# Routing operands and mixed expert sums of VectorE placed in PSUM in an eight-core attention and expert kernel

## The chip, the cores and the metric

The kernel runs on the eight cores of one Trainium2 chip, each with one of eight independent sequences; nothing passes between cores. A core has TensorE (PE: matmuls from SBUF into PSUM), VectorE (DVE), ScalarE (ACT), GpSimd (POOL) and SyncE (SP), which here issues all transfers. Engines run their own instruction lists in order and wait for each other through semaphores. The metric is device time in microseconds of the slowest core. A change of 0.5% of it is 0.7 us.

## The reference

For every sequence of 256 rows of 128 numbers:

```
x = x + cross_attention(layernorm(x), ctx, mask)        # 16 heads of 8
h = layernorm(x)
logits = h @ router_w                                    # 4 experts
topk_vals, topk_idx = top_k(logits, 2)
weights = sum(one_hot(topk_idx) * softmax(topk_vals))    # 0 for the two experts not chosen
for each expert e:                                       # hidden size 2730
    hidden = silu(h @ gate_w[e] + gate_b[e]) * (h @ up_w[e] + up_b[e])
    out_e = hidden @ down_w[e] + down_b[e]
x = x + sum over e of weights[e] * out_e
```

All four experts are computed for all rows; the weights then leave two of them. Everything is float32.

## The kernel before

**Stages.** A core first does the attention (0 to about 36 us), then the experts (about 36 to 136 us). Every large float32 product of the experts is made of three matmuls: each operand is split into a rounded high part and the rest (whi and wlo for weights, xhi and xlo for rows, hhi and hlo for hidden values), and the product of the two low parts is left out.

**Steps.** The experts run in 44 steps, 11 per expert. Step m takes a pair of 128-wide blocks of the hidden size; the last step of an expert is shorter. A step's work, by engine, in the order in which each engine runs it:

- SP loads the pair's gate, up and down weights (wraw, 384 KB) into a ring of six. The load of step m waits until POOL has finished step m - 6.
- ACT: silu of the gate product (L394, gact), hhi of step m - 1 (L410), the copy whi of the weights of step m + 3 (L416).
- POOL: wlo = wraw - whi (L281), 128x768 elements, both inputs and the output in SBUF. This runs back to back or nearly so.
- DVE: `top_two(m)` (the routing, only in steps 0 to 9), `hidden(m)` (L664, twice: (up + bias) * gact, from PSUM and SBUF into PSUM), `hidden_low(m - 1)` (L681: hlo = hidden - hhi), and in four places `mix(e)`.
- PE: six gate matmuls (L895, L896, L898), six up matmuls on the same lines, and six down matmuls of step m - 3 (L915, L916, L922). The up products of step m need a free one of three PSUM banks, so they wait until DVE has finished hlo of step m - 3. In the code this is `need(pe, s_hlo, m - UP_RING + 1)`.

So DVE's routing stands in DVE's queue ahead of the hidden values of its own step and of the low part of the step before.

**Routing.** PE's `route()` puts the logits into PSUM bank 7 (`misc`) behind step 2. `top_two` reduces them (step 3), compares every expert with every other one (step 4: cge and cgt, 32 numbers per partition), counts ranks (step 5), takes the two largest logits and their difference (step 6, L626 to L632). POOL turns the difference into an exponential (L298). Step 9 (L636 to L645) makes the weights mixw. PE transposes them behind its step 11's gate and up products (`transpose_shares`), ACT copies them out, and SP stores them to DRAM and loads them back spread over all partitions (mixb, 512 KB). SP does both ahead of the weight load of step 20.

**Mixing.** `mix(e)` multiplies the finished sum of an expert by its weights (L690: mixed) and adds it to acc (L696). For the first three experts it runs in DVE's steps 19, 25 and 36, for the last one at the very end. Two PSUM banks, `down_bank`, take the experts' sums in turn. PE starts an expert's sum in a bank when the mix of the expert two before has read it.

Of the kernel before, what the change touches and what calls it, by code (L numbers as in the profile page):

```python
# [7 lines left out]
AX = mybir.AxisListType  # L8
# [4 lines left out]
P = 128  # L13
# [40 lines left out]
def program(nc, x, ctxT, mask, wts, wo_heads, bv, bo, consts, wpair, wlast, biases, dbT, router, shares, out):  # L54
    ctx = ExitStack()
    with ctx:
# [43 lines left out]
        acc = sb("acc", [P, S])  # L100
        mixed = sb("mixed", [P, S])
        rw, rsplit = sb("rw", [P, E]), sb("rsplit", [P, 2, E], F32R)
        lg = sb("lg", [P, QT, E])
        cge, cgt = sb("cge", [P, QT, E, E]), sb("cgt", [P, QT, E, E])
        rank, wexp = sb("rank", [P, QT, E]), sb("wexp", [P, QT, E])
        ltop, wsum = sb("ltop", [P, QT]), sb("wsum", [P, QT])
        share, second = sb("share", [P, QT]), sb("second", [P, QT])
# [127 lines left out]
        def _(pool):  # L235
# [58 lines left out]
            for m in range(AHEAD, STEPS):  # L294
                if m == AHEAD + 7:

                    pool.wait_ge(s_top2, 11)
# [139 lines left out]
        def _(dve):  # L437
# [160 lines left out]
            def top_two(m):  # L598


                if m == 0:
                    dve.wait_ge(s_ffnc, 48)
                    dve.tensor_copy(rsplit[:, 0, :], rw[:, :]).then_inc(s_rsplit, 1)
                    dve.wait_ge(s_rsplit, 1)
                    dve.tensor_tensor(rsplit[:, 1, :], rw[:, :], rsplit[:, 0, :].bitcast(F32),
                                      ALU.subtract).then_inc(s_rsplit, 1)
                elif m == 3:
                    dve.wait_ge(s_rt, 1)
                    logits = logit_bank[:, 0:QT * 2 * E].rearrange("p (t h e) -> p t e h", h=2, e=E)
                    dve.tensor_reduce(lg[:, :, :], logits, AX.X, ALU.add).then_inc(s_top2, 1)  # L610
                elif m == 4:
                    dve.wait_ge(s_top2, 1)
                    dve.tensor_tensor(cge[:, :, :, :], other, own, ALU.is_ge).then_inc(s_top2, 1)
                    dve.tensor_tensor(cgt[:, :, :, :], other, own, ALU.is_gt).then_inc(s_top2, 1)
                    dve.tensor_reduce(ltop[:, :], lg[:, :, :], AX.X, ALU.max).then_inc(s_top2, 1)
                elif m == 5:
                    dve.wait_ge(s_top2, 4)
                    dve.tensor_tensor(cge[:, :, :, :], cge[:, :, :, :], before, ALU.mult).then_inc(s_top2, 1)
                    dve.tensor_tensor(cgt[:, :, :, :], cgt[:, :, :, :], after, ALU.mult).then_inc(s_top2, 1)
                    dve.wait_ge(s_top2, 6)  # L620
                    dve.tensor_tensor(cge[:, :, :, :], cge[:, :, :, :], cgt[:, :, :, :], ALU.add).then_inc(s_top2, 1)
                    dve.wait_ge(s_top2, 7)
                    dve.tensor_reduce(rank[:, :, :], cge[:, :, :, :], AX.X, ALU.add).then_inc(s_top2, 1)
                elif m == 6:
                    dve.wait_ge(s_top2, 8)
                    dve.scalar_tensor_tensor(out=lg[:, :, :], in0=rank[:, :, :], scalar=1.5, in1=lg[:, :, :],  # L626
                                             op0=ALU.is_lt, op1=ALU.mult).then_inc(s_top2, 1)
                    dve.wait_ge(s_top2, 9)
                    dve.tensor_reduce(wsum[:, :], lg[:, :, :], AX.X, ALU.add).then_inc(s_top2, 1)
                    dve.wait_ge(s_top2, 10)  # L630

                    dve.scalar_tensor_tensor(out=share[:, :], in0=ltop[:, :], scalar=-2.0, in1=wsum[:, :],  # L632
                                             op0=ALU.mult, op1=ALU.add).then_inc(s_top2, 1)
                elif m == 9:
                    dve.wait_ge(s_rexp, 1)
                    dve.scalar_tensor_tensor(out=wexp[:, :, :], in0=rank[:, :, :], scalar=0.5,  # L636
                                             in1=second[:, :].unsqueeze(2).to_broadcast([P, QT, E]),
                                             op0=ALU.is_lt, op1=ALU.max).then_inc(s_top2, 1)
                    dve.tensor_scalar(wsum[:, :], second[:, :], 1.0, None, ALU.add).then_inc(s_top2, 1)
                    dve.wait_ge(s_top2, 13)  # L640
                    dve.reciprocal(share[:, :], wsum[:, :]).then_inc(s_top2, 1)
                    dve.scalar_tensor_tensor(out=rank[:, :, :], in0=rank[:, :, :], scalar=1.5, in1=wexp[:, :, :],
                                             op0=ALU.is_lt, op1=ALU.mult).then_inc(s_top2, 1)
                    dve.wait_ge(s_top2, 15)
                    dve.tensor_tensor(mixw[:, :, :], rank[:, :, :], share[:, :].unsqueeze(2).to_broadcast([P, QT, E]),  # L645
                                      ALU.mult).then_inc(s_top2, 1)
# [37 lines left out]
            def mix(e):  # L684

                dve.wait_ge(s_down, PAIRS * (e + 1))
                dve.wait_ge(s_mixb, 16)
                need(dve, s_add, e)
                by_tile = lambda v: v.rearrange("p (t n) -> p t n", t=QT)
# [21 lines left out]
        def _(pe):  # L711
# [177 lines left out]
            def transpose_shares():  # L889
                pe.wait_ge(s_top2, 16)  # L890
                pe.transpose(mix_bank[0:QT * E, 0:P], mixw[:, :, :].rearrange("p t e -> p (t e)"), ident).then_inc(s_mixt, 1)
# [8 lines left out]
            def down(m):  # L900
# [141 lines left out]
```

## Time and profile before

| | us |
|---|---|
| measured time, median of 3 runs | 140.53 |
| lowest and highest run | 140.01 and 140.56 |
| span of the profiled execution (its slowest core, core 3) | 138.8 |
| spans of the eight cores | 136.8 to 138.8 |
| PE busy | 127.7 (92%) |
| ACT busy | 115.3 (83%) |
| DVE busy | 108.0 (78%) |
| POOL busy | 99.6 (72%) |

The profiled execution's own time is given as its span, from the first to the last instruction of the slowest core. The measured time is 1.7 us more than that. Busy time of PE is modelled, and a matmul that is listed as 0.28 us long starts 0.12 us behind the one before it, so the starts tell more than the lengths.

### The profile page before, as it was taken

The page shows a single profiled execution, that of the slowest core. Times are in us where ns is not written, and L with a number is a line of the kernel's source. Part 1 is how long each engine was busy: PE and PEld are TensorE (multiplying, and loading weights), DVE is VectorE, ACT ScalarE, POOL GpSimd, SP SyncE. Part 2 cuts the span into 40 slices and gives each one's busy share as a digit, 9 for nine tenths or more (in the row PEclk, how much of TensorE's full clock was granted, in tenths as well). Part 3 has the DMA queues.
Part 4 walks back from the last instruction along what each step waited for, and adds up shares of the span by engine and source line. Part 5 has one row for each costly group of instructions (what it writes and reads, how often), then busy time and mean ns, then how long its engine had stood idle before and what let it go on. Part 6 is the DMA issues. An engine that isn't in the chain of part 4 may idle for free.

```text
span 138.8 us, 3209 instructions; the slowest of 8 cores (136.8 to 138.8 us)
## 1 busy us (share of the span) xinstructions
PE 127.7 (92%) x1095; PEld 119.4 (86%) x1095; DVE 108.0 (78%) x284; ACT 115.3 (83%) x250; POOL 99.6 (72%) x74
## 2 busy tenths in 40 slices
PE   7399599999799999958999999999999999999990
PEld 5277488887499989958999999999999999999980
DVE  1369999995637999999566869978976877997782
ACT  4358999986389989939699999999999999999550
POOL 3436699992238988965788897899797899889200
PEclk9999999999999999996899999999999999999999
DMA  4839930433003567573479766757656767300001
GB/s 57 186 58 279 314 150 0 112 115 120 0 5 113 116 213 194 161 211 116 115 159 316 209 165 200 214 142 197 187 171 205 196 166 214 101 0 0 5 0 38
DMA packets 8800, 19.14 MB, mean 138 GB/s; under 512 B 1224, under 2 KB 3024, under 8 KB 8784
## 3 DMA queue, kind: packets, MB, share of 16 engines
q1 hardware_dynamic: 8784, 18.94, 48.6%
q8 instruction: 9, 0.15, 0.5%
q14 instruction: 7, 0.06, 0.1%
HBM read 18.80 MB, written 0.14 MB: 136 GB/s over the span
## 4 chain that ended last, share of the span: by engine, by line
PE 70%; DVE 13%; ACT 7%; issue 3%; DMA 3%; POOL 1%; SPq 0%; DVEq 0%; ACTq 0%
PE bank L895 12%; PE bank L896 12%; PE bank L898 12%; PE bank L922 6%; PE bank L916 6%; PE bank L915 6%; PE bank L776 5%; PE bank L792 3%; ACT gact L394 3%; DMA w<-in_wts 3%; PE bank L764 2%; DVE hlo L681 2%; DVE bank L664 2%; PE bank L714 2%; ACT whi L416 2%
## 5 line engine op out<-in xcount | busy, mean ns | idle before, releaser
L281 POOL TENSOR_TENSOR wlo<-wraw,whi 128x768 fp32r<-128x768 f32 (+1 forms) x44 | 80.9, 1840 | 17.0 <-ACT whi L416 15.8
L895 PE MATMUL bank<-xhi,whi 128*128 128x256 f32 x172 | 49.5, 288 | 2.4 <-DVE hlo L681 2.0
L664 DVE SCALAR_TENSOR_TENSOR bank<-bank,wbias,gact 128x256 f32<-128x256 f32 x84 | 37.2, 487 | 17.9 <-ACT gact L394 16.4
L896 PE MATMUL bank<-xhi,wlo 128*128 128x256 f32 x172 | 48.9, 284 | 0.0
L898 PE MATMUL bank<-xlo,whi 128*128 128x256 f32 x172 | 48.6, 283 | 0.0
L394 ACT ACTIVATE gact<-bank,wbias 128x256 f32<-128x256 f32 x88 | 37.1, 479 | 5.4 <-PE bank L898 4.4
L895 PEld LDWEIGHTS bank<-xhi,whi 128*128 128x128 f32 x172 | 33.0, 192 | 3.2 <-DVE hlo L681 2.4
L416 ACT ACTIVATE whi<-wraw 128x768 fp32r<-128x768 f32 (+1 forms) x41 | 34.7, 847 | 0.0
L898 PEld LDWEIGHTS bank<-xlo,whi 128*128 128x128 f32 x172 | 33.0, 192 | 0.0
L896 PEld LDWEIGHTS bank<-xhi,wlo 128*128 128x128 f32 x172 | 32.9, 191 | 0.0
L681 DVE TENSOR_TENSOR hlo<-bank,hhi 128x512 fp32r<-128x512 f32 x40 | 27.3, 683 | 0.2
L410 ACT ACTIVATE hhi<-bank 128x512 fp32r<-128x512 f32 x40 | 24.2, 604 | 3.2 <-DVE bank L664 2.6
L915 PE MATMUL bank<-hhi,whi 128*128 128x256 f32 x84 | 22.3, 286 | 0.0
L916 PE MATMUL bank<-hhi,wlo 128*128 128x256 f32 x84 | 22.3, 285 | 0.0
L922 PE MATMUL bank<-hlo,whi 128*128 128x256 f32 x84 | 17.5, 287 | 0.1
L916 PEld LDWEIGHTS bank<-hhi,wlo 128*128 128x128 f32 x84 | 16.2, 193 | 0.0
L915 PEld LDWEIGHTS bank<-hhi,whi 128*128 128x128 f32 x84 | 16.2, 193 | 0.0
L922 PEld LDWEIGHTS bank<-hlo,whi 128*128 128x128 f32 x84 | 13.4, 194 | 0.3 <-DVE hlo L681 0.3
L339 ACT ACTIVATE prob<-bank,negtop 128x256 f32<-128x256 f32 x32 | 13.3, 502 | 0.0
L516 DVE CUSTOM_DVE_ANT_0 bank<-bank,maskb 128x256 f32<-128x256 f32 x32 | 12.7, 453 | 0.0
L193 POOL TENSOR_TENSOR qhead<-qkpack,cst 128x512 fp32r<-128x512 f32 x7 | 7.1, 1043 | 4.8 <-DVE qkpack L461 4.8
L776 PE MATMUL bank<-cst,prob 128*128 128x128 f32 x64 | 9.5, 274 | 0.0
(121 smaller groups left out, 142.5 us busy)
## 6 DMA issues: line engine op xcount, KB each, us to landing
wraw<-in_wpair SPq DMA_DIRECT2D x40, 384.0 KB, 4.0
wraw<-in_wlast SPq DMA_DIRECT2D x4, 320.0 KB, 3.6
mixb<-shares SPq DMA_DIRECT2D x1, 512.0 KB, 4.8
mask_sb<-in_mask SPq DMA_DIRECT2D x2, 128.0 KB, 3.8
x<-in_x SPq DMA_DIRECT2D x1, 128.0 KB, 2.3
w<-in_wts SPq DMA_DIRECT2D x1, 128.0 KB, 4.2
ctx_sb<-in_ctxT SPq DMA_DIRECT2D x1, 128.0 KB, 4.1
w<-in_wts SPq DMA_DIRECT2D x2, 64.0 KB, 5.8
```

What stands on the lines that cost most here:

```text
L281: pool.tensor_tensor(lo[:, 0:w], raw[:, 0:w], hi[:, 0:w].bitcast(F32), ALU.subtract).then_inc(s_w, 1)
L394: ins = act.activation(gact[m % 2][0:rows, c * S:(c + 1) * S], gate_bank[m % 2][0:rows, c * S:(c + 1) * S], ACT.Silu, bias=wbias[0:rows, e ...
L410: act.activation(hhi[m % HID_RING][:, :], up_bank[m % UP_RING][:, :], ACT.Copy).then_inc(s_hhi, 1)
L416: act.activation(whi[m % SPLIT_RING][:, 0:w], wraw[m % RAW_RING][:, 0:w], ACT.Copy).then_inc(s_wha, 1)
L664: ins = dve.scalar_tensor_tensor(out=dst, in0=src, scalar=bias, in1=gate, op0=ALU.add, op1=ALU.mult)
L681: dve.tensor_tensor(hlo[m % HID_RING][:, :], up_bank[m % UP_RING][:, :], hhi[m % HID_RING][:, :].bitcast(F32), ALU.subtract).then_inc(s_hl ...
L895: pe.matmul(dst, hi, xhi[:, :], start=True, stop=False)
L896: pe.matmul(dst, lo, xhi[:, :], start=False, stop=False)
L898: return pe.matmul(dst, hi, xlo[:, :], start=False, stop=True)
L915: pe.matmul(dst, hi[:, at[c]], high[c], start=(pair, c) == (0, 0), stop=False)
L916: pe.matmul(dst, lo[:, at[c]], high[c], start=False, stop=False)
L922: ins = pe.matmul(dst, hi[:, at[c]], low[c], start=False, stop=False)
```

## The change

Three things change on VectorE, and one wait on TensorE.

- In `top_two`, copies of small values are put into unused columns of PSUM bank 7 (columns 64 to 189, behind the logits). Each operation that had two tensor inputs in SBUF now has one of them in PSUM. Two further reductions are needed, since lg and rank are wanted in SBUF and in PSUM (L618 and L632 of the changed kernel). The semaphore counts move up by one or two for that.
- In `mix`, the product goes back into its own PSUM bank (`summed`) instead of the SBUF tile mixed, and the addition to acc reads it there.
- A `down` bank is thus free only when the addition is done, so PE waits for s_add in place of s_mix before an expert's first down matmul.

No instruction changes its place; POOL's operations stay as they are, with both inputs in SBUF.

```diff
+        def routing(at, *shape):
+            names = " ".join("tef"[:len(shape)])
+            n = math.prod(shape)
+            kept = misc[:, at:at + n]
+            return kept.rearrange(f"p ({names}) -> p {names}", **dict(zip("tef", shape))) if len(shape) > 1 else kept
+
+        lg_ps, cge_ps, cgt_ps = routing(64, QT, E), routing(96, QT, E, E), routing(128, QT, E, E)
+        rank_ps, chosen_ps, wexp_ps = routing(160, QT, E), routing(168, QT, E), routing(176, QT, E)
+        wsum_ps, both_ps = routing(184, QT), routing(188, QT)
...
-            other = lg[:, :, :].unsqueeze(2).to_broadcast([P, QT, E, E])
+            other = lg_ps.unsqueeze(2).to_broadcast([P, QT, E, E])
...
                     dve.tensor_reduce(lg[:, :, :], logits, AX.X, ALU.add).then_inc(s_top2, 1)
+                    dve.tensor_reduce(lg_ps, logits, AX.X, ALU.add).then_inc(s_top2, 1)
                 elif m == 4:
-                    dve.wait_ge(s_top2, 1)
-                    dve.tensor_tensor(cge[:, :, :, :], other, own, ALU.is_ge).then_inc(s_top2, 1)
-                    dve.tensor_tensor(cgt[:, :, :, :], other, own, ALU.is_gt).then_inc(s_top2, 1)
+                    dve.wait_ge(s_top2, 2)
+                    dve.tensor_tensor(cge_ps, other, own, ALU.is_ge).then_inc(s_top2, 1)
+                    dve.tensor_tensor(cgt_ps, other, own, ALU.is_gt).then_inc(s_top2, 1)
                     dve.tensor_reduce(ltop[:, :], lg[:, :, :], AX.X, ALU.max).then_inc(s_top2, 1)
                 elif m == 5:
...
+                    dve.tensor_tensor(cge[:, :, :, :], cge_ps, before, ALU.mult).then_inc(s_top2, 1)
+                    dve.tensor_tensor(cgt_ps, cgt_ps, after, ALU.mult).then_inc(s_top2, 1)
                     dve.wait_ge(s_top2, 7)
+                    dve.tensor_tensor(cge[:, :, :, :], cgt_ps, cge[:, :, :, :], ALU.add).then_inc(s_top2, 1)
+                    dve.wait_ge(s_top2, 8)
                     dve.tensor_reduce(rank[:, :, :], cge[:, :, :, :], AX.X, ALU.add).then_inc(s_top2, 1)
+                    dve.tensor_reduce(rank_ps, cge[:, :, :, :], AX.X, ALU.add).then_inc(s_top2, 1)
                 elif m == 6:
-                    dve.wait_ge(s_top2, 8)
-                    dve.scalar_tensor_tensor(out=lg[:, :, :], in0=rank[:, :, :], scalar=1.5, in1=lg[:, :, :],
+                    dve.wait_ge(s_top2, 10)
+                    dve.scalar_tensor_tensor(out=chosen_ps, in0=rank_ps, scalar=1.5, in1=lg[:, :, :],
                                              op0=ALU.is_lt, op1=ALU.mult).then_inc(s_top2, 1)
...
                 elif m == 9:
                     dve.wait_ge(s_rexp, 1)
-                    dve.scalar_tensor_tensor(out=wexp[:, :, :], in0=rank[:, :, :], scalar=0.5,
+                    dve.scalar_tensor_tensor(out=wexp_ps, in0=rank_ps, scalar=0.5,
                                              in1=second[:, :].unsqueeze(2).to_broadcast([P, QT, E]),
                                              op0=ALU.is_lt, op1=ALU.max).then_inc(s_top2, 1)
-                    dve.tensor_scalar(wsum[:, :], second[:, :], 1.0, None, ALU.add).then_inc(s_top2, 1)
-                    dve.wait_ge(s_top2, 13)
-                    dve.reciprocal(share[:, :], wsum[:, :]).then_inc(s_top2, 1)
-                    dve.scalar_tensor_tensor(out=rank[:, :, :], in0=rank[:, :, :], scalar=1.5, in1=wexp[:, :, :],
+                    dve.tensor_scalar(wsum_ps, second[:, :], 1.0, None, ALU.add).then_inc(s_top2, 1)
+                    dve.wait_ge(s_top2, 15)
+                    dve.reciprocal(share[:, :], wsum_ps).then_inc(s_top2, 1)
+                    dve.scalar_tensor_tensor(out=chosen_ps, in0=rank[:, :, :], scalar=1.5, in1=wexp_ps,
                                              op0=ALU.is_lt, op1=ALU.mult).then_inc(s_top2, 1)
...
-                dve.scalar_tensor_tensor(out=by_tile(mixed[:, :]), in0=by_tile(down_bank[e % 2][:, 0:S]),
-                                         scalar=db_sb[:, e:e + 1], in1=mixb[:, :, e, :],
+                summed = down_bank[e % 2][:, 0:S]
+                by_tile = summed.rearrange("p (t n) -> p t n", t=QT)
+                dve.scalar_tensor_tensor(out=by_tile, in0=by_tile, scalar=db_sb[:, e:e + 1], in1=mixb[:, :, e, :],
                                          op0=ALU.add, op1=ALU.mult).then_inc(s_mix, 1)
...
-                dve.tensor_tensor(acc[:, :], acc[:, :], mixed[:, :], ALU.add).then_inc(s_add, 1)
+                dve.tensor_tensor(acc[:, :], summed, acc[:, :], ALU.add).then_inc(s_add, 1)
...
                 if pair == 0:
-                    need(pe, s_mix, e - 1)
+                    need(pe, s_add, e - 1)
```

## Rows read from the trace of the kernel before

**Rows 1.** Timeline of VectorE, core 3, step 9: start, length in us, engine, line
```profile
57.60 1.68 DVE L636 SCALAR_TENSOR_TENSOR wexp<-rank,second 128x8 f32<-128x8 f32 x1
...
59.48 1.74 DVE L642 SCALAR_TENSOR_TENSOR rank<-rank,wexp 128x8 f32<-128x8 f32 x1
61.25 0.17 DVE L645 TENSOR_TENSOR mixw<-rank,share 128x8 f32<-128x8 f32 x1
61.34 0.88 DVE L664 SCALAR_TENSOR_TENSOR bank<-bank,wbias,gact 128x256 f32<-128x256 f32 x2
62.13 0.68 DVE L681 TENSOR_TENSOR hlo<-bank,hhi 128x512 fp32r<-128x512 f32 x1
```
**Rows 2.** Timeline of TensorE, core 3; idle time before it and releaser in brackets
```profile
46.96 0.28 PE L895 MATMUL bank<-xhi,whi 128*128 128x256 f32 x1
...
49.09 0.28 PE L895 MATMUL bank<-xhi,whi 128*128 128x256 f32 x1
...
56.24 0.28 PE L895 MATMUL bank<-xhi,whi 128*128 128x256 f32 x1
...
60.74 0.28 PE L898 MATMUL bank<-xlo,whi 128*128 128x256 f32 x1
62.87 0.39 PE L895 MATMUL bank<-xhi,whi 128*128 128x256 f32 x1 [1.85 <-DVE hlo L681]
```
**Rows 3.** Busy time by stretch, core 3: PE, PEld, DVE, ACT, POOL, granted clock, DMA
```profile
60.00:62.00 2.00, 1.02 (x9) 0.81 (x7) 1.97 (x4) 0.11 (x1) 1.19 (x1) 1.00 0.75 181
64.00:66.00 2.00, 2.00 (x11) 2.00 (x11) 1.95 (x5) 1.82 (x6) 1.81 (x2) 0.50 0.04 17
100.00:120.00 20.00, 20.00 (x171) 20.00 (x170) 15.38 (x33) 19.51 (x41) 17.59 (x11) 1.00 0.67 192
```
**Rows 4.** Timeline of GpSimd, core 3, two of its 44 subtractions
```profile
48.56 1.84 POOL L281 TENSOR_TENSOR wlo<-wraw,whi 128x768 fp32r<-128x768 f32 x1
...
59.35 1.84 POOL L281 TENSOR_TENSOR wlo<-wraw,whi 128x768 fp32r<-128x768 f32 x1
```
**Rows 5.** VectorE's groups by line and shape, core 3: busy us, mean ns, idle before
```profile
L664 DVE SCALAR_TENSOR_TENSOR bank<-bank,wbias,gact 128x256 f32<-128x256 f32 x84 | 37.2, 487 | 17.9 <-ACT gact L394 16.4 <-PE bank L898 1.5
...
L690 DVE SCALAR_TENSOR_TENSOR mixed<-bank,db_sb,mixb 128x256 f32<-128x256 f32 x4 | 1.9, 479 | 0.6 <-PE bank L927 0.6
...
L613 DVE TENSOR_TENSOR cge<-lg 128x32 f32<-128x32 f32 x1 | 1.7, 1714 | 0.0
...
L674 DVE TENSOR_TENSOR hlo<-bank,hhi 128x256 fp32r<-128x256 f32 x4 | 1.7, 415 | 0.0
...
L626 DVE SCALAR_TENSOR_TENSOR lg<-rank,lg 128x8 f32<-128x8 f32 x1 | 0.6, 557 | 0.0
L618 DVE TENSOR_TENSOR cge<-cge,cst 128x32 f32<-128x32 f32 x1 | 0.5, 460 | 0.0
```
**Rows 6.** The instructions of line L696, core 3: shortest, median, longest in ns
```profile
L696 DVE TENSOR_TENSOR acc<-acc,mixed x4: 426/1428/1433, 84.6 to 136.2; 128x256 f32<-128x256 f32 x4
```
**Rows 7.** Core 0's first gate matmul and last mix, from its timeline
```profile
37.12 0.39 PE L895 MATMUL bank<-xhi,whi 128*128 128x256 f32 x1 [0.37 <-ACT xhi L359]
...
133.69 0.48 DVE L690 SCALAR_TENSOR_TENSOR mixed<-bank,db_sb,mixb 128x256 f32<-128x256 f32 x1 [0.60 <-PE bank L927]
```
**Rows 8.** The same two instructions on core 3
```profile
37.58 0.39 PE L895 MATMUL bank<-xhi,whi 128*128 128x256 f32 x1 [0.37 <-ACT xhi L359]
...
135.68 0.48 DVE L690 SCALAR_TENSOR_TENSOR mixed<-bank,db_sb,mixb 128x256 f32<-128x256 f32 x1 [0.59 <-PE bank L927]
```
**Rows 9.** Cores: span from first to last instruction, mean granted TensorE clock
```profile
core 1: 137.9 us, clock 0.995
```
**Rows 10.** Core 1: SP's load of step 20, a wait of ScalarE, a wait of TensorE
```profile
69.61 0.43 SPq L228 DMA_DIRECT2D wraw<-in_wpair  x1
...
ACT whi L416 <- DMA wraw<-in_wpair: 1.0, 1, 1.0
...
86.61 0.39 PE L895 MATMUL bank<-xhi,whi 128*128 128x256 f32 x1 [0.35 <-DVE hlo L681]
```

More of the change, by code:

```diff
@@ L1 @@
+import math
 from contextlib import ExitStack
@@ L100, in program @@
         acc = sb("acc", [P, S])
-        mixed = sb("mixed", [P, S])
         rw, rsplit = sb("rw", [P, E]), sb("rsplit", [P, 2, E], F32R)
[L103 to L106, printed above, removed]
+        lg, cge = sb("lg", [P, QT, E]), sb("cge", [P, QT, E, E])
+        rank, ltop = sb("rank", [P, QT, E]), sb("ltop", [P, QT])
         share, second = sb("share", [P, QT]), sb("second", [P, QT])
@@ L295, in _ @@
                 if m == AHEAD + 7:
-                    pool.wait_ge(s_top2, 11)
+                    pool.wait_ge(s_top2, 13)
                     pool.tensor_tensor(second[:, :], euler[:, :], share[:, :], ALU.pow).then_inc(s_rexp, 1)
@@ L615, in top_two @@
+                    dve.tensor_tensor(cge_ps, other, own, ALU.is_ge).then_inc(s_top2, 1)
+                    dve.tensor_tensor(cgt_ps, other, own, ALU.is_gt).then_inc(s_top2, 1)
                     dve.tensor_reduce(ltop[:, :], lg[:, :, :], AX.X, ALU.max).then_inc(s_top2, 1)
                 elif m == 5:
-                    dve.wait_ge(s_top2, 4)
-                    dve.tensor_tensor(cge[:, :, :, :], cge[:, :, :, :], before, ALU.mult).then_inc(s_top2, 1)
-                    dve.tensor_tensor(cgt[:, :, :, :], cgt[:, :, :, :], after, ALU.mult).then_inc(s_top2, 1)
@@ L620, in top_two @@
-                    dve.wait_ge(s_top2, 6)
-                    dve.tensor_tensor(cge[:, :, :, :], cge[:, :, :, :], cgt[:, :, :, :], ALU.add).then_inc(s_top2, 1)
+                    dve.wait_ge(s_top2, 5)
+                    dve.tensor_tensor(cge[:, :, :, :], cge_ps, before, ALU.mult).then_inc(s_top2, 1)
+                    dve.tensor_tensor(cgt_ps, cgt_ps, after, ALU.mult).then_inc(s_top2, 1)
                     dve.wait_ge(s_top2, 7)
+                    dve.tensor_tensor(cge[:, :, :, :], cgt_ps, cge[:, :, :, :], ALU.add).then_inc(s_top2, 1)
@@ L627, in top_two @@
                                              op0=ALU.is_lt, op1=ALU.mult).then_inc(s_top2, 1)
[L628 to L632, printed above, removed]
+                    dve.wait_ge(s_top2, 11)
+                    dve.tensor_reduce(both_ps, chosen_ps, AX.X, ALU.add).then_inc(s_top2, 1)
@@ L633, in top_two @@
+                    dve.wait_ge(s_top2, 12)
+                    dve.scalar_tensor_tensor(out=share[:, :], in0=ltop[:, :], scalar=-2.0, in1=both_ps,
                                              op0=ALU.mult, op1=ALU.add).then_inc(s_top2, 1)
@@ L635, in top_two @@
                     dve.wait_ge(s_rexp, 1)
[L636 removed]
+                    dve.scalar_tensor_tensor(out=wexp_ps, in0=rank_ps, scalar=0.5,
                                              in1=second[:, :].unsqueeze(2).to_broadcast([P, QT, E]),
                                              op0=ALU.is_lt, op1=ALU.max).then_inc(s_top2, 1)
[L639 to L642 removed]
+                    dve.tensor_scalar(wsum_ps, second[:, :], 1.0, None, ALU.add).then_inc(s_top2, 1)
+                    dve.wait_ge(s_top2, 15)
+                    dve.reciprocal(share[:, :], wsum_ps).then_inc(s_top2, 1)
+                    dve.scalar_tensor_tensor(out=chosen_ps, in0=rank[:, :, :], scalar=1.5, in1=wexp_ps,
                                              op0=ALU.is_lt, op1=ALU.mult).then_inc(s_top2, 1)
[L644 to L645 removed]
+                    dve.wait_ge(s_top2, 17)
+                    dve.tensor_tensor(mixw[:, :, :], chosen_ps, share[:, :].unsqueeze(2).to_broadcast([P, QT, E]),
                                       ALU.mult).then_inc(s_top2, 1)
@@ L889, in transpose_shares @@
             def transpose_shares():
-                pe.wait_ge(s_top2, 16)
+                pe.wait_ge(s_top2, 18)
                 pe.transpose(mix_bank[0:QT * E, 0:P], mixw[:, :, :].rearrange("p t e -> p (t e)"), ident).then_inc(s_mixt, 1)
```

1 line of the change is left out of this document (removed).

## The prediction

> **What bounds the kernel now.** I read the busy time by stretch first. From 100 to 120 us PE is busy all 20 us, at the full granted clock of 2.4 GHz, with 171 recorded matmuls, while DVE has 4.6 us idle [rows 3]. There PE sets the pace, and a microsecond taken from DVE is worth nothing. Between 60 and 62 us it is the other way round: DVE is busy 1.97 of 2 us, PE 1.02, and ACT 0.11 [rows 3]. So the second thing to read is PE's timeline there. A matmul starts at 60.74, the next one only at 62.87, and its releaser is DVE's hlo, L681 [rows 2]. PE's idle time is DVE's doing in this one place.
>
> The third view is DVE's own timeline of step 9. Ahead of the hlo that PE wants stand two routing operations of 8 elements, L636 with 1.68 us and L642 with 1.74 us, while L645 with as many elements takes 0.17 [rows 1]. What the slow ones do is seen beside POOL's timeline: L642 begins at 59.48 and ends at 61.22, and POOL's subtraction runs from 59.35 to 61.19 [rows 1, 4]. L613, from 46.80, is followed by POOL's next subtraction at 48.56 [rows 4], after 1.71 us of its own [rows 5]. They waited for POOL. The form of the operation decides: 84 of L664, with one tensor input in PSUM and one in SBUF, average 487 ns for 256 elements, L690 and L674 with PSUM and SBUF in and SBUF out 479 and 415 [rows 5], all beside a POOL that works most of the time. L696, with both inputs in SBUF, takes 426 ns at the end, where POOL has finished, and 1428 otherwise [rows 6]. So two tensor inputs in SBUF wait for a POOL operation under way; one in PSUM removes the wait, and an output in SBUF does no harm.
>
> Last, the clock. After the pause the granted clock of core 3 is 0.50, that is 1.2 GHz, over all of 64 to 66 us [rows 3]. Cores 0 and 1 had a pause as long and no such drop. From the first gate matmul to the last mix core 0 takes 133.69 - 37.12 = 96.57 us [rows 7], core 3 takes 135.68 - 37.58 = 98.10 [rows 8]. The drop costs 1.53 us.
>
> **The change part by part.** *Step 9.* The routing takes 61.34 - 57.60 = 3.74 us [rows 1]. Without the waits L636 and L642 fall to L645's 0.17: 3.74 - 1.51 - 1.57 = 0.66 us. DVE's hlo, and with it PE's release at 62.87, could come 3.08 us earlier, at 59.79. PE asked at 60.86 (60.74 plus the 0.12 between starts), so all of the pause goes: 62.87 - 60.86 = 2.01 us, and the first matmul after a pause follows 0.10 slower than in the stream. **2.1 us.**
>
> *Steps 4 to 6.* A step of PE takes 49.09 - 46.96 = 2.13 us in the stream [rows 2]. Three steps later PE should be at 55.48, and is at 56.24 [rows 2]: it has lost 0.76 us in three small waits for hlo. The causes are L613 (1.71), L618 (0.46) and L626 (0.56) against some 0.18 for a small operation that does not wait: 1.53, 0.28 and 0.38 us, 2.2 us of DVE in all [rows 5]. Two added reductions give back 0.2 to 0.4. What is left, 1.8 us or more, is over twice the 0.76. **0.75 us.**
>
> *The clock.* The drop is seen only behind the pause. With no pause from step 3 on I expect none. **1.5 us** on core 3, nothing on cores 0 and 1.
>
> *The price of PSUM.* Fifteen small operations now read or write PSUM. Rows bound this: 415 to 487 ns with PSUM [rows 5] against 426 without [rows 6] for 256 elements, so -0.01 to +0.06 us each, at most 0.9 us of DVE spread over steps 3 to 9. I take 0.02. It lies under PE's work as long as hlo is early enough; in step 9 that is 60.86 - 59.79 = 1.07 us if DVE comes no earlier to step 9, and 0.32 if PE also comes 0.75 earlier to it. The five operations there need 0.3 at most, so even then the cover holds.
>
> The Trainium skill, in "VectorE: DVE Perf Modes", section on the TRN2 errata, speaks against the change: it charges a VectorE operation that reads PSUM 120 cycles of fixed cost, against 58 from SBUF, at 0.96 GHz. By that, an estimate from this page, each moved operation costs 0.065 us more, hidden in the routing but not in the last addition, and the sum would be 136.3 instead of 136.2; the two rows with 415 and 426 do not show it.
>
> *One form that no row shows.* L639 becomes a scalar addition from SBUF into PSUM. If this form still waited for POOL, it would wait up to L613's 1.53 us, hlo would come at 61.3, and about 0.5 to 1.2 us of the pause would stay. At 0.16 to 0.17 us its neighbours give the other end, and I take that: its output takes no second input from SBUF.
>
> *Mixing.* L696 falls from 1.43 to about 0.42 us in three places. They lie where PE is never idle on core 3, so nothing follows. At the end both operations are on the path: L690 goes from 479 towards L664's 487, L696 from 426 towards L674's 415 [rows 5, 6]. That is zero within 0.07. POOL too is no longer held up; it waits for ACT anyway.
>
> *The new wait.* PE's first down matmul of the third expert waits for the addition behind mix 0, which DVE does in step 19; PE comes to it in step 25. For the fourth expert it is steps 25 and 36. Six steps of 2.13 us cover an operation of 0.43. Cost zero; without that cover it would be 0.43 us, twice.
>
> **The sum.** Core 3: 2.1 + 0.75 + 1.5 = 4.35 us, span 138.8 to about 134.4. Core 1 has span 137.9 [rows 9] and no drop in that place, so it gains 2.85 and would end at 135.05. But it has another pause, 0.35 us at 86.61, behind a wait of ACT for weights and a mix in DVE [rows 10]; with the mix 1.0 us shorter I expect this to go, with some 0.1 to either side: 134.6. So the slowest core ends at 134.4 to 135.05, 3.75 to 4.4 less than before. The median of the runs stands 1.7 us above the span, and I keep that. 140.53 - 4.3 = **136.2 us**.
>
> **The rivals.** *(A) The supply becomes the bound.* PE asks for step 11's weights at 59.40 instead of 60.15, and POOL starts its third subtraction of that stretch at 59.35 [rows 4], just when the second, for step 11, is done. That is no margin if POOL stays where it is; but POOL waits for ACT, and ACT for DVE, so it moves forward as well. Worse is the load of mixb. SP holds the weights of step 20 behind it. On core 1, which ran at the full clock, they were asked for at 69.61 and cost ACT 1.0 us [rows 10]. All cores would now be as fast as core 1 there, and reach the same memory together. Price 0.4 to 1.2 us: 136.6 to 137.4, in the middle 137.0. For it: core 1. Against: core 0 kept the same pace with no pause behind its own. Chance 14%.
>
> *(B) The clock drops all the same,* later or on another core, since its cause may not be the pause alone (two cores had the pause without it). Then 1.5 us come back: 137.7. Chance 8%.
>
> *(C) It does not do what it says:* the wait is for POOL whatever the place of the operand, or the scalar addition into PSUM keeps it. All of it kept: 140.5, or 140.7 with the added reductions. Rows 5 speak against it with 84 operations that never waited. Chance 4%; a part kept (137 to 138) 3%, which I count with B.
>
> *(D) Slower.* The weights of step 20 come so late that PE stands still at step 20 on the slowest core, and the clock drops behind that. It takes a pause of over 4.3 - 1.5 = 2.8 us to end above 140.53. POOL's lead over PE, some 1.5 us, comes on top, so the weights would have to be some 4.3 us late; 1.0 is what core 1 shows. With a pause of 3.5 us the time is 136.2 + 3.5 + 1.5 = 141.2. Chance 3%.
>
> **How the numbers follow.** Forecast (136.2, with its own ends 135.7 and 136.7 from the two cores and the price of PSUM) 68%, A 14%, B with the part kept 11%, C 4%, D 3%. Faster by over 0.5% (0.7 us, about what a measurement can tell) are the forecast, A and B: 93%. Within 0.5% is C: 4%. Slower: 3%. A range from 135.4 to 137.8 takes in the forecast, A and nearly all of B; beyond lie C, D and a little of B.
>
> **What would show it.** Right: in DVE's groups no routing operation above 0.3 us, and L696's successor near 0.42 four times; no pause of PE behind DVE's hlo between 48 and 64 us; a granted clock of 1.00 from 38 us to the end on all cores; 93.7 to 94.4 us from the first gate matmul to the last mix. A is shown by ACT waiting for wraw near step 20 and PE idle behind it; B by a stretch at 0.50; C by routing operations that still end when POOL does. The forecast is wrong if PE loses time to something else once DVE is early, or if the 84 operations of L664 owe their freedom to something other than the operand in PSUM.

## The result and the profile after

| | before | after |
|---|---|---|
| measured time, median of 4 runs each, us | 140.46 | 136.75 |
| lowest and highest, us | 140.01 and 140.56 | 136.33 and 136.88 |
| ratio after to before, 95% interval | | 0.9741 (0.9722 to 0.9761) |
| profiled execution: its time and the span of its slowest core, us | span 138.8 (core 3) | 136.88, span 135.0 (core 4) |

The change saves 3.71 us. The forecast was 136.2, so it was 0.55 us too low: inside its range, and just above the forecast's own ends of 135.7 and 136.7. The first lines of the page after, with the busy shares and the granted clock in 40 slices:

```profile
span 135.0 us, 3211 instructions; the slowest of 8 cores (132.2 to 135.0 us)
...
PE 126.6 (94%) x1095; PEld 118.8 (88%) x1095; DVE 100.6 (74%) x286; ACT 114.3 (85%) x250; POOL 99.6 (74%) x74
...
PEclk9999999999999999999999999999999999999999
```

VectorE has 7.4 us less to do (108.0 before), and no slice shows a lowered clock. The routing's operations are now all short. VectorE's groups by line and shape on core 4, from 36 us on (busy us, mean ns, idle before them); the columns are those of [rows 5]:

```profile
L673 DVE SCALAR_TENSOR_TENSOR bank<-bank,wbias,gact 128x256 f32<-128x256 f32 x84 | 37.3, 488 | 21.9 <-ACT gact L402 21.9
...
L700 DVE SCALAR_TENSOR_TENSOR bank<-bank,db_sb,mixb 128x256 f32<-128x256 f32 x4 | 1.9, 485 | 0.6 <-PE bank L936 0.6
L705 DVE TENSOR_TENSOR acc<-bank,acc 128x256 f32<-128x256 f32 x4 | 1.7, 424 | 0.1
...
L627 DVE TENSOR_TENSOR bank<-bank,cst 128x32 f32<-128x32 f32 x1 | 0.2, 193 | 0.0
...
L621 DVE TENSOR_TENSOR bank<-bank,lg 128x32 f32<-128x32 f32 x1 | 0.2, 189 | 0.0
```

L627 is the longest routing operation. L621 does what L613 did in 1714 ns [rows 5]. The addition, L705, takes 424 ns four times; its forerunner took 1428 in the median [rows 6]. In step 9 (VectorE's timeline, core 4, beside [rows 1]) five operations take 57.37 - 56.69 = 0.68 us in place of 3.74:

```profile
56.69 0.17 DVE L645 SCALAR_TENSOR_TENSOR bank<-bank,second 128x8 f32<-128x8 f32 x1
56.76 0.15 DVE L648 TENSOR_SCALAR bank<-second 128x2 f32<-128x2 f32 x1
...
57.04 0.15 DVE L651 SCALAR_TENSOR_TENSOR bank<-rank,bank 128x8 f32<-128x8 f32 x1
57.23 0.17 DVE L654 TENSOR_TENSOR mixw<-bank,share 128x8 f32<-128x8 f32 x1
57.37 0.88 DVE L673 SCALAR_TENSOR_TENSOR bank<-bank,wbias,gact 128x256 f32<-128x256 f32 x2
```

What is left to explain is the missing half microsecond. The waits of core 4 from 36 us on (in total, times, longest) have no wait of PE for hlo any more, but two new ones:

```profile
ACT whi L424 <- DMA wraw<-in_wpair: 1.8, 1, 1.8
...
PE bank L904 <- POOL wlo L289: 0.3, 1, 0.3
```

The chain of core 4 that ends in this wait of PE, in order of time (start, us, what):

```profile
62.92 3.63 DMA shares<-mixT
...
66.57 0.35 SPq L230
...
66.96 9.29 DMA wraw<-in_wpair
...
76.27 0.86 ACT whi L424
...
77.20 1.86 POOL wlo L289
...
79.10 0.38 PE bank L904
```

The store of the shares takes 3.63 us, SP then issues the load of mixb (L230), and only behind it, at 66.96, the load of the weights of step 20. Those land 9.29 us later. ACT has waited 1.8 us for them, POOL's subtraction follows, and PE stands still ahead of the first gate matmul of the step. The wait is listed as 0.3 us, but PE's starts show more: steps 19 and 20 take 0.53 us longer on core 4 than on core 0 (81.32 - 76.51 = 4.81 against 80.34 - 76.06 = 4.28). That is rival A of the prediction, on the core that ends last.

Its price is read from the experts' length, from the first gate matmul to the last mix, as in [rows 7, 8]. First core 4, then core 0 (one fence each, from their timelines):

```profile
37.53 0.38 PE L904 MATMUL bank<-xhi,whi 128*128 128x256 f32 x1 [0.37 <-ACT xhi L367]
...
131.96 0.49 DVE L700 SCALAR_TENSOR_TENSOR bank<-bank,db_sb,mixb 128x256 f32<-128x256 f32 x1 [0.60 <-PE bank L936]
```
```profile
37.10 0.38 PE L904 MATMUL bank<-xhi,whi 128*128 128x256 f32 x1 [0.37 <-ACT xhi L367]
...
131.01 0.49 DVE L700 SCALAR_TENSOR_TENSOR bank<-bank,db_sb,mixb 128x256 f32<-128x256 f32 x1 [0.59 <-PE bank L936]
```

Core 4 takes 94.43 us, core 0 takes 93.91. Read in the same way, core 6 takes 94.38 and the other five 93.84 to 93.91. ACT waited 1.7 and 1.8 us for weights on cores 6 and 4, 1.0 us on cores 1 and 3, not at all on the rest. So weights that are 1.0 us late cost nothing, and weights that are 1.8 us late cost 0.5.

### The profile page after: what moved, and what is told of

Read it like the earlier page. It is cut to its first block, busy times and chain, and to the rows that moved or that the text cites. A ratio compares the mean times of both kernels' runs of the same rounds, so it can differ in the third digit from the quotient of the medians.

```text
span 135.0 us, 3211 instructions; the slowest of 8 cores (132.2 to 135.0 us)
## 1 busy us (share of the span) xinstructions
PE 126.6 (94%) x1095; PEld 118.8 (88%) x1095; DVE 100.6 (74%) x286; ACT 114.3 (85%) x250; POOL 99.6 (74%) x74
## 4 chain that ended last, share of the span: by engine, by line
PE 71%; DMA 12%; DVE 5%; POOL 4%; ACT 3%; issue 2%; SPq 1%; ACTq 0%; DVEq 0%
PE bank L904 12%; PE bank L907 12%; PE bank L905 12%; DMA wraw<-in_wpair 7%; PE bank L931 6%; PE bank L924 5%; PE bank L925 5%; PE bank L785 5%; PE bank L801 3%; PE bank L723 3%; POOL wlo L289 3%; PE bank L773 3%; DMA shares<-mixT 3%; DMA ctx_sb<-in_ctxT 2%; DVE bank L524 2%
## 5 line engine op out<-in xcount | busy, mean ns | idle before, releaser
L904 PE MATMUL bank<-xhi,whi 128*128 128x256 f32 x172 | 48.8, 284 | 0.7 <-ACT xhi L367 0.4
L905 PE MATMUL bank<-xhi,wlo 128*128 128x256 f32 x172 | 48.3, 281 | 0.0
L402 ACT ACTIVATE gact<-bank,wbias 128x256 f32<-128x256 f32 x88 | 37.6, 491 | 4.1 <-PE bank L907 3.0
L424 ACT ACTIVATE whi<-wraw 128x768 fp32r<-128x768 f32 (+1 forms) x41 | 35.5, 866 | 1.8 <-DMA wraw<-in_wpair 1.8
L904 PEld LDWEIGHTS bank<-xhi,whi 128*128 128x128 f32 x172 | 32.4, 188 | 1.1 <-ACT xhi L367 0.6
L905 PEld LDWEIGHTS bank<-xhi,wlo 128*128 128x128 f32 x172 | 32.3, 188 | 0.0
L418 ACT ACTIVATE hhi<-bank 128x512 fp32r<-128x512 f32 x40 | 24.8, 620 | 0.0
(123 smaller groups left out, 136.6 us busy)
```

The source lines that it names most:

```text
L402: ins = act.activation(gact[m % 2][0:rows, c * S:(c + 1) * S], gate_bank[m % 2][0:rows, c * S:(c + 1) * S], ACT.Silu, bias=wbias[0:rows, e ...
L418: act.activation(hhi[m % HID_RING][:, :], up_bank[m % UP_RING][:, :], ACT.Copy).then_inc(s_hhi, 1)
L424: act.activation(whi[m % SPLIT_RING][:, 0:w], wraw[m % RAW_RING][:, 0:w], ACT.Copy).then_inc(s_wha, 1)
L904: pe.matmul(dst, hi, xhi[:, :], start=True, stop=False)
L905: pe.matmul(dst, lo, xhi[:, :], start=False, stop=False)
```

## The experiments

**Two kinds of chip.** The runs below fell on four chips. On two of them (the runs e and f) the kernel before took 144.58 us (25 runs) and 144.23 us (23 runs), and the granted clock fell from 1.00 to 0.81 between 44 and 48 us. It was 0.81 on all cores from 48 to 56 us, and 0.81 to 0.93 in longer stretches from there to 120 us. They are called chips at 0.81 here. On the third (g) the kernel before took 140.38 us, as in the result. On the fourth (h) it took 145.37. So measured times are compared only within one chip; the experts' lengths are compared between chips too, where the granted clock is 1.00. What the clock hides on a chip at 0.81 is read from its traces. The changed kernel itself was run only for the result; the runs e1, f1 and f3 come nearest to it on the chips at 0.81.

**The routing alone** (e1): the new `top_two`, the old mix.

```diff
+                dve.scalar_tensor_tensor(out=by_tile(mixed[:, :]), in0=by_tile(down_bank[e % 2][:, 0:S]),
...
+                dve.tensor_tensor(acc[:, :], acc[:, :], mixed[:, :], ALU.add).then_inc(s_add, 1)
```

> The changed routing with the old mix (mixed in SBUF, L696 with two SBUF inputs again). Theory (the routing's waits are the whole gain): 136.7 to 137.1 us; the three additions of 1.43 us come back, and only on a core whose weights of step 20 are late may they add up to 0.4 us of pause behind mix 0. Rival (the mix carries a good part of the gain): 138 us or more.

**The mix alone** (e2): the old `top_two`, the new mix.

```diff
+                dve.tensor_tensor(acc[:, :], summed, acc[:, :], ALU.add).then_inc(s_add, 1)
...
+                    need(pe, s_add, e - 1)
```

> The old routing with the changed mix. Theory: 140.4 us, within 0.3 of the kernel before; additions of 0.42 us in all four places, PE's pause of 1.85 us in step 11 and the stretch at 1.2 GHz behind it unchanged. Rival (the mix carries a good part of the gain): 139 us or less.

Measured: e1 144.83 us, without a ratio, and e2 144.73, ratio 1.001 (0.997 to 1.005). Both were expected to show a time at the full clock, and neither could, since PE at 0.81 never waited for hlo behind step 9's routing, not even with the old routing of e2. Busy time by stretch of e2, core 2 (PE, PEld, DVE, ACT, POOL, granted clock, DMA):

```profile
36.00:46.00 10.00, 9.14 (x73) 8.74 (x74) 5.79 (x17) 8.21 (x21) 5.44 (x4) 1.00 0.20 48
48.00:56.00 8.00, 8.00 (x62) 8.00 (x61) 7.80 (x22) 7.19 (x16) 6.85 (x6) 0.81 0.68 192
56.00:66.00 10.00, 10.00 (x78) 9.98 (x77) 8.69 (x20) 9.08 (x21) 8.59 (x5) 0.83 0.68 179
100.00:120.00 20.00, 20.00 (x152) 20.00 (x152) 13.48 (x28) 17.53 (x35) 15.39 (x9) 0.81 0.57 172
```

PE does 152 matmuls in 20 us, against 171 at 1.00 [rows 3], and is busy throughout 56 to 66 us. The operations themselves split as expected. In e2 the routing's first comparison and step 9's first operation still wait, and the addition doesn't (VectorE's groups of e2):

```profile
L612 DVE TENSOR_TENSOR cge<-lg 128x32 f32<-128x32 f32 x1 | 1.7, 1704 | 0.0
L695 DVE TENSOR_TENSOR acc<-bank,acc 128x256 f32<-128x256 f32 x4 | 1.7, 425 | 0.1
L635 DVE SCALAR_TENSOR_TENSOR wexp<-rank,second 128x8 f32<-128x8 f32 x1 | 1.7, 1667 | 0.0
```

In e1 it is the other way round: no routing operation is above 0.19 us, and the addition is slow (VectorE's groups of e1):

```profile
L706 DVE TENSOR_TENSOR acc<-acc,mixed 128x256 f32<-128x256 f32 x4 | 4.7, 1168 | 0.1
```

**The two slow operations of step 9 alone** (e3): the kernel before, with an operand of L636 and L642 in PSUM, and the scalar addition left in SBUF.

```diff
+                    dve.scalar_tensor_tensor(out=wexp_ps, in0=rank_ps, scalar=0.5,
...
                     dve.tensor_scalar(wsum[:, :], second[:, :], 1.0, None, ALU.add).then_inc(s_top2, 1)
...
+                    dve.scalar_tensor_tensor(out=rank[:, :, :], in0=rank[:, :, :], scalar=1.5, in1=wexp_ps,
```

> Of the kernel before only L636 and L642 of step 9 get an operand in PSUM (one more reduction in step 5 for it); steps 4 to 6 and the mix are as before. Theory: the long pause and the clock drop go, the three small waits of PE in steps 6 to 8 (0.75 us) stay: 140.5 - 2.1 - 1.5 + 0.2 to 0.5 for late weights = 137.1 to 137.5 us. Rival (the waits of steps 4 to 6 are made up for later and cost nothing in the end): 136.7 us.

Measured: 144.60 us, ratio 1.0012 (0.9966 to 1.0057). The trace held what the prediction did not have. VectorE's timeline of e3, core 1, step 9, and behind it GpSimd's:

```profile
57.44 0.17 DVE L638 SCALAR_TENSOR_TENSOR bank<-bank,second 128x8 f32<-128x8 f32 x1
57.51 1.60 DVE L641 TENSOR_SCALAR wsum<-second 128x2 f32<-128x2 f32 x1
59.14 0.17 DVE L643 RECIPROCAL share<-wsum 128x2 f32<-128x2 f32 x1
59.23 0.14 DVE L644 SCALAR_TENSOR_TENSOR rank<-rank,bank 128x8 f32<-128x8 f32 x1
```
```profile
55.70 3.38 POOL L282 TENSOR_TENSOR wlo<-wraw,whi 128x640 fp32r<-128x640 f32 x2
```

L638, now with PSUM, is free beside POOL's subtraction. (L644 is short too, but it ran when POOL was idle, so it tells nothing.) The scalar addition, from SBUF to SBUF with one tensor input, took 1.60 us: it ended at 59.11, where POOL's pair of subtractions ended at 59.08. On all eight cores it took 1.59 to 1.61 us and ended 0.02 to 0.03 us behind POOL. In the kernel before it had stood behind an operation that waited for POOL itself, and so ran in a gap. In the changed kernel the same addition writes to PSUM (L648 above) and takes 0.15. So the wait is not a matter of two inputs alone. One operation left as it was would have kept about half of VectorE's delay: 1.60 us against the 3.08 that the prediction takes out.

**Outputs alone** (e4): L613, L636 and L642 of the kernel before write to PSUM, and go on reading two inputs in SBUF.

```diff
+                    dve.tensor_tensor(cge_ps, other, own, ALU.is_ge).then_inc(s_top2, 1)
...
+                    dve.scalar_tensor_tensor(out=wexp_ps, in0=rank[:, :, :], scalar=0.5,
```

> Of the kernel before L613, L636 and L642 write their output to PSUM, but keep both tensor inputs in SBUF; one copy of 8 elements is added in step 9. Theory (two inputs in SBUF make the wait, whatever the output): each of the three still lasts 1.5 to 1.8 us and ends with POOL's subtraction; 140.3 to 140.8 us. Rival (any access to PSUM takes an operation out of POOL's way): 0.2 us each and 136.8 to 137.3 us.

Measured: 144.75 us, ratio 1.001 (0.9975 to 1.0045), on a chip at 0.81 that can't tell a time of step 9. VectorE's groups of e4, core 1:

```profile
L615 DVE TENSOR_TENSOR bank<-lg 128x32 f32<-128x32 f32 x1 | 1.7, 1704 | 0.0
L638 DVE SCALAR_TENSOR_TENSOR bank<-rank,second 128x8 f32<-128x8 f32 x1 | 1.7, 1667 | 0.0
```

With two inputs in SBUF an output in PSUM doesn't help: both still wait. The third, L646, took 155 ns: it ran from 59.57 to 59.72, between two subtractions of POOL (the next one began at 59.71). So it tells nothing of its output, but it shows that two inputs in SBUF are not slow by themselves.

**Four kernels on another chip** (f1 to f4). It turned out to be at 0.81 as well.

The routing alone once more (f1), against all of step 9 with the scalar addition in PSUM too, steps 3 to 6 and the mix as before (f2):

```diff
+                    dve.tensor_scalar(wsum_ps, second[:, :], 1.0, None, ALU.add).then_inc(s_top2, 1)
...
+                    dve.reciprocal(share[:, :], wsum_ps).then_inc(s_top2, 1)
```

> The changed routing with the old mix (two SBUF inputs in L696), as before, for a chip on which TensorE holds the full clock. Theory: ratio 0.975 to 0.980 (136.9 to 137.6 us if the kernel before takes 140.5); three additions of 1.43 us are back, and add to a pause only where the weights of step 20 are late. Rival (the mix carries a good part): ratio 0.985 or more. On a chip that holds TensorE at 0.81 in the routing's stretch: ratio 1.00, since DVE's waits are hidden there.

> Of the kernel before only step 9 has its operands in PSUM: L636, L642, and the scalar addition L639 writes to PSUM too (from SBUF to SBUF it lasted 1.60 us and ended with POOL's subtraction when it was the first such operation of the step). Steps 4 to 6 and the mix are as before. Theory: no operation of step 9 above 0.2 us; no long pause, no drop; the three small waits, 0.75 us, stay: ratio 0.977 to 0.984 (137.3 to 138.2 us). Rival (the small waits cost nothing in the end, since a later limit takes it all): 0.974. On a chip that holds TensorE at 0.81: ratio 1.00.

The changed kernel with the load of mixb two steps later, behind the weights of steps 20 and 21 (f3):

```diff
                     sp.dma_start(shares, mixT[:, :]).then_inc(s_shares, 16)
+                if m == SHARES_AT + 2:
                     sp.wait_ge(s_shares, 16)
```

> The changed kernel with SP's load of mixb two weight loads later, at step 22, so that SP does not stand still between the store of the shares and their load, and the weights of steps 20 and 21 go ahead of it. Theory (the 0.5 us by which the changed kernel missed 136.2 is the wait of ScalarE for step 20's weights on the slowest core): no wait of ACT for wraw above 0.3 us, no pause of PE behind POOL, experts 93.8 to 93.95 us on every core, 136.2 to 136.5 us, ratio 0.969 to 0.973. Rival (the rest is the late start of the slowest core alone): 136.75 us, ratio 0.974. A third way: mixb comes too late for mix 0 in step 19, and DVE waits: 137 us or more.

The changed kernel with a reduction of 3.2 us on VectorE ahead of step 9, so that the pause comes back without any wait for POOL (f4):

```diff
                 elif m == 9:
+                    dve.tensor_reduce(spare[:, 0:23], ident.unsqueeze(1).to_broadcast([P, 23, P]), AX.X, ALU.add)
```

> The changed kernel with one reduction of some 3.1 us (23 x 128 elements, one input in SBUF) put ahead of step 9's routing on DVE, the time that the change took out of that step. Theory (DVE's lateness there makes the pause, the pause makes the clock drop): a pause of 1.8 to 2.2 us in step 11 as in the kernel before, a granted clock of 0.5 behind it on most cores, and 2 to 3.6 us more than the changed kernel: 139.3 to 140.3 us. Rival (the drop has another cause): the pause without the drop on all cores, 138.8 us. If DVE's time in step 9 did not matter: 136.8 us.

Measured: f1 143.91 us, ratio 0.9981 (0.9955 to 1.0008); f2 143.81, 0.9968 (0.9939 to 0.9997); f3 143.94, 0.9968 (0.994 to 0.9996). These three gain 0.3% or less. In f4 the reduction brings back a pause of 0.9 us behind hlo (core 5); its profiled execution took 144.42 us, and it has no ratio. In f3 ACT never waits for wraw, but in f1, with mixb's load in its old place, it doesn't either, so f3 can't test the late weights. The main point of these four is the chip: at 0.81 the gain is all but gone, because PE needs longer for its matmuls and VectorE's late hlo is early enough: without the added reduction no core of them waits for hlo ahead of a gate or up product.

**The same with weights of zero** (g1, g2, h1, h2). On the chance that the clock depends on the numbers multiplied, the experts' weight matrices were set to zero, all else as it was. The output of these four leaves out the experts' share.

```diff
+    gw, uw, dw = (np.zeros_like(a(w)) for w in (gate_w, up_w, down_w))
```

> As f2 (only step 9 has its operands in PSUM), but with zeros for the experts' gate, up and down weights, which changes no instruction, no transfer and no size; the output leaves the experts' share out. The two chips of the runs so far granted TensorE 0.81 from the routing on, against 1.00 on the chip of the first comparison; with zero weights TensorE should switch less, and I expect 1.00 again. Read from the trace, not from a ratio to the kernel before, which keeps its weights. Theory: no pause in step 11, no stretch at 0.50, the three small waits in steps 6 to 8 stay: from the first gate matmul to the last mix 94.5 to 94.8 us on cores whose weights come in time (changed kernel: 93.85 to 93.9; kernel before: 98.1 with the drop, 96.6 without). Rival (the small waits are made up for): 93.9.

> As f4 (a reduction of some 3.1 us ahead of step 9's routing on DVE in the changed kernel), with zeros for the experts' weights; the output leaves the experts' share out. Theory (DVE's lateness makes the pause, the pause the drop): PE stands 1.8 to 2.2 us in step 11 on all cores, and behind it the granted clock is 0.50 for some 3 us on most cores: experts 95.9 to 96.1 us on cores without the drop, 97.4 to 97.6 with it. Rival (the drop has another cause): the pause everywhere, the drop nowhere, 96 us on all cores.

> The kernel before with zeros for the experts' weights; the output leaves the experts' share out. It tells whether the clock drop needs more than a pause: the pause here is 1.85 us, in g2 it was 1.66, with zero weights too, and no core of g2 dropped. Theory (the pause makes the drop, and 1.66 us is just too short or fell badly): pause of 1.8 to 1.9 us on all cores and a stretch at 0.50 behind it on most, experts 98.1 us there. Rival (with zero weights the pause makes no drop, so the real weights have a part in it): 96.5 to 96.6 us on all cores, no 0.50.

> As f3 (the changed kernel, mixb loaded at step 22 instead of 20), with zeros for the experts' weights; the output leaves the experts' share out. Theory: ACT waits for wraw by less than 0.3 us on all eight cores (changed kernel: 1.0 to 1.8 on four of eight), no pause of PE from 48 us to the last step, experts 93.85 to 93.9 us on all cores (changed kernel: 94.4 on two). Rival (the transfers are short of time in any order): waits of over 0.5 us move to steps 21 to 24. If mixb lands too late, DVE waits ahead of mix 0.

*h1, the kernel before:* 140.48 us (3 runs, 140.34 to 140.49), on a chip where the same kernel with its real weights took 145.37 at mean granted clocks of 0.89 to 0.95. The pause of 1.9 us is there on all eight cores, and behind it the clock falls on seven. The stretch from 64 to 66 us, core 3 and then core 2 (columns as in [rows 3]):

```profile
64.00:66.00 2.00, 2.00 (x11) 2.00 (x11) 1.94 (x5) 1.74 (x5) 1.81 (x2) 0.50 0.02 6
```
```profile
64.00:66.00 2.00, 2.00 (x19) 2.00 (x18) 1.92 (x5) 2.00 (x7) 1.84 (x1) 1.00 0.24 97
```

Core 3 takes 135.59 - 37.49 = 98.10 us for the experts, core 2, which kept its clock, 134.49 - 37.83 = 96.66. That is the picture of [rows 7, 8] again, so the zero weights leave the mechanism as it was, and these runs can be read for it.

*g1, all of step 9 alone:* 137.63 us (two runs), ratio 0.9799 (0.9664 to 0.9934) to the kernel before with real weights on that chip. No core pauses in step 11 or loses its clock in the experts, which take 94.43 to 94.53 us on six cores. Against core 0's 96.57 before that is 2.0 to 2.1 us less, which is step 9's. Steps 4 to 6 still cost what they did: step 9 begins 56.01 - 37.37 = 18.64 us behind the first gate matmul on core 0, as in the kernel before. On the other two cores, 3 and 4, the experts take 95.25 and 95.44 us. Waits of core 3 from there, and behind them VectorE's timeline of the first mix:

```profile
ACT whi L418 <- DMA wraw<-in_wpair: 1.2, 1, 1.2
...
PE bank L898 <- DVE hlo L684: 0.6, 1, 0.6
```
```profile
81.15 0.47 DVE L693 SCALAR_TENSOR_TENSOR mixed<-bank,db_sb,mixb 128x256 f32<-128x256 f32 x1
81.66 1.43 DVE L699 TENSOR_TENSOR acc<-acc,mixed 128x256 f32<-128x256 f32 x1
83.01 0.87 DVE L667 SCALAR_TENSOR_TENSOR bank<-bank,wbias,gact 128x256 f32<-128x256 f32 x2
```

Weights that come 1.2 us late cost 0.8 us here (95.25 - 94.43). In the kernel before, where core 1's came 1.0 us late [rows 10], its experts took 134.81 - 37.60 = 97.21 us, 0.64 more than core 0's. With the new mix 1.0 us cost nothing and 1.8 us cost 0.5. The old addition of 1.43 us falls just where VectorE has to catch up; that it is the reason is read from these cores, as no run changed the mix alone at the full clock.

*g2, the pause brought back by a reduction:* 138.28 us (138.03 and 138.54). TensorE's timeline of core 3 shows the pause, and the stretch behind it the clock:

```profile
61.80 0.39 PE L906 MATMUL bank<-xhi,whi 128*128 128x256 f32 x1 [1.66 <-DVE hlo L692]
```
```profile
62.00:64.00 2.00, 2.00 (x18) 1.98 (x18) 1.91 (x5) 2.00 (x6) 1.34 (x1) 1.00 0.57 189
64.00:66.00 2.00, 2.00 (x19) 2.00 (x18) 1.48 (x5) 2.00 (x6) 1.83 (x2) 1.00 0.14 14
```

All eight cores pause for 1.7 us, and none loses its clock: the rival of what was expected. The experts take 95.62 us, 1.74 more than without the pause. So a late hlo costs PE its own length, with no wait for POOL in it, and the 1.5 us of the clock are a second thing that follows the pause of 1.85 us mostly (six of eight cores before, seven of eight in h1) and this shorter one never.

*h2, the load of mixb two steps later:* 137.28 us (136.46 to 137.41). No core waits for the weights of step 20, and the experts take 93.84 to 93.91 us on all eight: the 0.5 us of the changed kernel's core 4 is gone. The time is not better all the same. Core 6 sets it, whose first gate matmul stands at 38.62 (its timeline):

```profile
38.62 0.39 PE L905 MATMUL bank<-xhi,whi 128*128 128x256 f32 x1 [0.37 <-ACT xhi L368]
```

That is 1.1 us later than on any core of the changed kernel (35.27 to 37.53), and comes from the attention, which neither edit touches. The two kernels didn't run on one chip with the same weights, so whether h2's edit beats the changed kernel in the median is not shown.

## Why the prediction was right, and where it was not

**The sum.** It can now be made with measured terms, for the slowest core of each profiled execution: experts 98.10 us on core 3 before, 94.43 on core 4 after, 3.67 less. The measured times differ by 3.71. Where the pause and the small waits were won is read from core 0, which kept its clock before and had its weights in time after. These are its first gate matmuls of steps 9 and 12, before and then after (TensorE's timelines); the first and the last instruction of its experts stand in [rows 7] and above.

```profile
55.76 0.28 PE L895 MATMUL bank<-xhi,whi 128*128 128x256 f32 x1
...
64.04 0.28 PE L895 MATMUL bank<-xhi,whi 128*128 128x256 f32 x1
```
```profile
55.06 0.28 PE L904 MATMUL bank<-xhi,whi 128*128 128x256 f32 x1
...
61.21 0.28 PE L904 MATMUL bank<-xhi,whi 128*128 128x256 f32 x1
```

| term | forecast, us | measured, us | from |
|---|---|---|---|
| pause of step 9 | 2.1 | 2.13 | core 0, steps 9 to 11: 8.28 before - 6.15 after |
| steps 4 to 6 | 0.75 | 0.68 | core 0, up to step 9: 18.64 before - 17.96 after |
| later steps | 0 | -0.15 | core 0, from step 12 on: 69.65 before - 69.80 after |
| clock | 1.5 | 1.53 | before: 98.10 - 96.57, gone after |
| late weights of step 20 | 0 (rival A: 0.4 to 1.2) | -0.52 | after: 93.91 (core 0) - 94.43 (core 4) |
| sum | 4.35 | 3.67 | |

The measured terms lead from core 3 before over core 0 before and after to core 4 after, so they add up by themselves; what they test is each size.

- **Step 9** went as forecast: 0.68 us of routing in place of 3.74 (0.66 forecast), no pause of PE. That it was the wait for POOL is shown by e2 and e3, where the operations left in SBUF still take 1.60 to 1.70 us and end with POOL's subtraction, and that a late hlo is what PE pays for by g2.
- **Steps 4 to 6** went as forecast too, 0.07 us under it.
- **Later steps** were not in the sum. From step 12 on most full steps of PE take 2.14 us after and 2.13 before, without a wait, and 0.15 us of the gain goes back. The same 2.14 is seen in h2, and 2.13 in g1, g2 and h1, so neither the weights nor the new mix is the reason: the two that take 2.14 are those in which PE never waited for hlo. Why is open.
- **The clock** went as forecast: 1.00 on all eight cores from 38 us to the last matmul, and no core takes the 98.1 us of one that dropped. Rival B didn't come.
- **The step that failed** is in the sum: it let core 3 end at 134.4 and core 1 at 134.6 with the weights of step 20 in time, and left late weights to rival A, at 14%. They came 1.7 and 1.8 us late on two cores of eight, one of them the slowest, and cost it 0.52 us: within A's price of 0.4 to 1.2, and 136.75 lies in A's 136.6 to 137.4. So the range held, but what came was A and not the forecast. That the time missed by 0.55 and A cost 0.52 is partly luck, as the other misses nearly cancel; the other executions of the result were not traced. What spoke for A stood in the text (all cores ask the memory together); core 0, which had no pause behind its load, weighed too much against it. h2 bears out the cause: with mixb's load behind the weights no core waits, where four cores of g1, with zero weights too, waited 0.4 to 1.4 us.
- **Rivals C and D** fell: the operand's place decides (e2, e4), and late weights of 1.8 us cost PE 0.5 us ahead of its step, far from 2.8.
- **"Two tensor inputs in SBUF wait"** was right but not all. An output in SBUF can do harm: the scalar addition with one input and its output in SBUF waited 1.60 us in e3. The Trainium skill, "SBUF — State Buffer", section on who interferes with whom, has both: a VectorE instruction with two inputs from SBUF contends with a GpSimd instruction that reads SBUF, and `tensor_scalar` can enter two-port modes, in which it can contend as well. The runs agree, with waits of 1.70 and 1.60 us; the mode itself is in no trace. For the scalar addition into PSUM the prediction took the low end, 0.17 us, and measured is 0.15. Its reason, that no second input comes from SBUF, was not enough: e3's addition has none either and waits. It was right because the change had moved the output too.
- **The price of PSUM** was nil within the measurement: 424 ns for the addition against 426 with both inputs in SBUF [rows 6], 0.15 to 0.19 us for each routing operation. The 0.065 us per operation, which the prediction estimated from the Trainium skill ("VectorE: DVE Perf Modes", section on the TRN2 errata), doesn't show.
- **Mixing** was said to be worth nothing on core 3, and to free core 1 of its second pause. The cores agree: weights 1.0 us late cost 0.64 us on core 1 before and nothing on cores 1 and 3 after.
- **The condition that was not named:** the whole gain assumes a TensorE at full clock. On the chip at 0.81 of the runs f the new routing gave 0.9981 (0.9955 to 1.0008), step 9 alone 0.9968 (0.9939 to 0.9997), and the changed kernel with a later mixb 0.9968 (0.994 to 0.9996).

**Left open.** The routing alone and the mix alone were not run at the full clock with real weights. What decides between a pause of 1.66 us and one of 1.85 for the clock was not settled; in one and the same program core 2 of h1 kept its clock behind a pause of 1.86, and core 0 lost it behind one of 1.84. Nor was it tried whether a POOL operation that only writes would hold VectorE up.

## What to carry to other kernels

Where GpSimd streams over SBUF all the time, look through VectorE's groups for operations of a few elements that take over a microsecond and end when one of GpSimd's does: they wait for it. Here an operand in unused PSUM columns freed them at no cost that could be measured. Move every operation of such a chain, the single-input ones from SBUF to SBUF too, since the wait passes on to the next one left. Then ask what the earlier engine makes late: here it was a load that was queued behind a slower one, and on chips with a lower clock at most 0.3% was left to gain.

## What the runs showed of the hardware

- The wait moves along a chain. In g1, where four of step 9's five operations had PSUM, the last, L648 with both inputs in SBUF, took 1.17 us on core 3 (from 58.00 to 59.17), against 0.17 before [rows 1]. It was still early enough for PE.
- The lowered clock of whole runs depends on the data. On one chip one program took 145.37 us with its real weights, at mean granted clocks of 0.89 to 0.95, and 140.48 with zeros, at 0.985 to 0.997. The Trainium skill, "TensorE: Matmul & The Clock Gate", section "Seeing it yourself", tells of a limiter of current that all-zero operands do not trip; the zero-weight runs agree, at 1.00 in all of the experts but the stretch behind h1's pause. It depends on the chip as well: on those of the result and of the runs g the kernel before had means of 0.97 to 1.00 with its real weights.
- A load that lands late may be late by its neighbours: the weights of step 20 came 9.29 us after their issue behind mixb on core 4, and cost ACT from 0 to 1.8 us on eight cores of one execution.
